# Eight high-half weight copies moved from ScalarE to GpSimd in a fused attention and expert kernel

## What was changed

Units 48 to 55 get their high halves from GpSimd, in pairs: after the scales of group 0, after its routing, after the scales of group 1 and after its routing. ScalarE keeps units 56 to 63 and makes some of them one step earlier; the low halves of units 48 to 55 move to other steps. ScalarE's wait for expert 6's load goes to GpSimd, and ScalarE waits for the low half of unit 55 before unit 56.

```diff
-HIGH_AT = {8: (48,), 9: (49,), 12: (50,), 13: (51,), 16: (52,), 17: (53,), 18: (54,), 20: (55,), 21: (56,), 23: (57,),
-           24: (58,), 25: (59,), 27: (60,), 28: (61,), 29: (62,), 30: (63,)}
-LOW_AT = {10: (48, 49), 14: (50, 51), 18: (52, 53), 19: (54,), 22: (55, 56), 24: (57,), 25: (58,), 26: (59,), 28: (60,),
+POOL_HIGHS = ((48, 49), (50, 51), (52, 53), (54, 55))
+HIGH_AT = {20: (56,), 22: (57,), 23: (58,), 24: (59,), 26: (60,), 28: (61,), 29: (62,), 30: (63,)}
+LOW_AT = {11: (48, 49), 13: (50, 51), 15: (52, 53), 18: (54, 55), 22: (56,), 24: (57,), 25: (58,), 26: (59,), 28: (60,),
           29: (61,), 30: (62,)}
...
+            def highs(units):
+
+                pool.wait_ge(w_late, 32)
+                for n in units:
+                    split_by(pool, n - 1 if n == NEARLY * NW else n - GAP)
+                    nc.gpsimd.tensor_scalar(w_split[:, n * 2 * D:n * 2 * D + D], wall[:, (n + GAP) * D:(n + GAP + 1) * D],
+                                            WSCALE, 1.0, ALU.mult, ALU.mult).then_inc(high_done, 1)
+
             for g in range(2 * NTURN):
                 scale(seq, g, g % 2)
+                if g < len(POOL_HIGHS) // 2:
+                    highs(POOL_HIGHS[2 * g])
                 if g >= 2:
                     renumber(seq, g // 2 - 1, g % 2)
                 route(g, g % 2)
+                if g < len(POOL_HIGHS) // 2:
+                    highs(POOL_HIGHS[2 * g + 1])
...
                 for n in HIGH_AT.get(k, ()):
-                    if n == NEARLY * NW:
-                        act.wait_ge(w_late, 32)
+                    if n == (E - 1) * NW:
+                        split_by(act, n - 1)
                     if n >= (E - 1) * NW:
                         act.wait_ge(w_last[n % NW], 16)
                     high(n)
```

## What the kernel has to compute

```python
x = x + attention(layernorm(x), ctx)          # softmax(q k^T / sqrt(512)) v, with Wq, Wk, Wv, Wo and biases
h = layernorm(x)                              # 4096 x 512
idx = argmax(softmax(h @ Wg + bg))            # one of E = 8 experts
y = gelu(h @ W1[e] + b1[e]) @ W2[e] + b2[e]   # W1, W2: 8 x 512 x 512
out = x + y[e = idx]
```

## Where the time went without the edit

| | |
|---|---|
| median of 3 runs | 446.81 us |
| lowest, highest | 444.45, 450.92 us |
| profiled execution: time, span | 449.43 us, 447.6 us |
| mean granted clock | 0.975 |
| busy in the span | PE 404.5 us (90%), DVE 318.3 us (71%), ACT 248.7 us (56%), POOL 238.9 us (53%) |
| POOL waits for DVE `slot_index`, 133 to 205 us | 18.1 us, 6 times |
| ACT waits for DVE `neg_row_max`, 133 to 205 us | 13.1 us, 9 times |

### Profiler output for the unedited kernel

The page is one execution under the profiler, slowest core; times in us unless marked ns, Lnnn a source line. Parts: engine busy times, 40 slices in busy tenths (PEclk is TensorE's granted clock), DMA queues, the critical chain, the costliest instruction groups (busy, mean ns, idle before and its releaser), DMA issues.

```text
span 447.6 us, 8711 instructions
## 1 busy us (share of the span) xinstructions
PE 404.5 (90%) x2035; PEld 222.6 (50%) x2035; DVE 318.3 (71%) x654; ACT 248.7 (56%) x568; POOL 238.9 (53%) x309
## 2 busy tenths in 40 slices
PE   6989999997999997888796999999999998999980
PEld 2566665465777766555342444444444443444430
DVE  0276648797577876968879578787869877888650
ACT  1251116678888886666463765556556555555630
POOL 5004926501048786386668247665656564677740
PEclk9999999999999998997999999999999999999996
DMA  7999799922636678237698699887988888888610
GB/s 255 229 376 399 269 393 374 387 83 76 257 96 189 190 224 296 70 121 205 177 267 239 161 277 259 242 258 213 277 229 252 229 236 248 245 251 260 184 50 0
DMA packets 77965, 101.18 MB, mean 226 GB/s; under 512 B 9057, under 2 KB 49005, under 8 KB 76134
## 3 DMA queue, kind: packets, MB, share of 16 engines
q1 hardware_dynamic: 69646, 80.74, 60.7%
q0 software_dynamic: 6400, 19.65, 12.0%
q10 hardware_dynamic: 1880, 0.31, 0.4%
HBM read 70.80 MB, written 31.28 MB: 228 GB/s over the span
## 4 chain that ended last, share of the span: by engine, by line
PE 50%; DVE 14%; DMA 14%; issue 6%; ACT 5%; SPq 4%; POOL 3%; ACTq 0%; DVEq 0%; POOLq 0%
PE bank L1552 17%; PE bank L1555 8%; PE bank L1503 5%; PE bank L1487 4%; DMA hidden_blocks<-work 4%; PE bank L1339 4%; PE bank L1394 3%; DVE expert_weights L1025 3%; DMA work<-hidden_blocks 3%; DMA routed_rows<-work,slot_index 2%; PE bank L1479 2%; DMA expert_weights<-in_x 2%; ACT expert_weights L787 2%; DMA expert_weights<-in_L_ffn_W 2%; SPq L546 1%
## 5 line engine op out<-in xcount | busy, mean ns | idle before, releaser
L1552 PE MATMUL bank<-expert_weights 128*128 x312 | 73.8, 379 | 5.8 <-DVE expert_weights L1169 5.0
L1552 PE MATMUL bank<-expert_weights,ey_bias_split_then_geluT 128*128 x312 | 75.4, 385 | 3.9 <-DVE ey_bias_split_then_geluT L1245 3.9
L740 POOL DMA_INDIRECT out_x<-keys_values_then_rows_b x39 | 41.4, 1061 | 69.1 <-DVE keys_values_then_rows_b L1251 64.3
L922 ACT ACTIVATE work<-work,b_columns 128x128 f32<-128x128 f32 x148 | 47.3, 390 | 22.1 <-DVE work L1240 16.0
L1240 DVE STREAM_TRANSPOSE work<-work 128x512 f32<-128x512 f32 x37 | 42.5, 1149 | 21.4 <-DMA work<-hidden_blocks 21.3
L916 ACT ACTIVATE work<-bank 128x512 f32<-128x512 f32 x37 | 22.1, 596 | 58.2 <-PE bank L1555 52.1
L1552 PEld LDWEIGHTS bank<-expert_weights 128*128 128x128 f16 x312 | 30.5, 98 | 45.0 <-issue 11.2
L1552 PEld LDWEIGHTS bank<-expert_weights,ey_bias_split_then_geluT 128*128 128x128 f16 x312 | 30.8, 99 | 41.9 <-issue 7.7
L787 ACT ACTIVATE expert_weights<-expert_weights 128x512 f16<-128x512 f32 x56 | 33.9, 624 | 26.0 <-DVE expert_weights L1025 19.1
L734 POOL TENSOR_TENSOR keys_values_then_rows_b<-keys_values_then_rows_b 128x512 f32<-128x512 f32 x31 | 43.2, 1393 | 8.2 <-POOL keys_values_then_rows_b L726 8.2
L703 POOL DMA_INDIRECT routed_rows<-work,slot_index x32 | 32.9, 1029 | 26.9 <-DVE slot_index L1114 19.1
(11 more groups left out here) (206 smaller groups left out, 723.7 us busy)
## 6 DMA issues: line engine op xcount, KB each, us to landing
expert_weights<-in_L_ffn_W SPq DMA_DIRECT2D x14, 1024.0 KB, 10.1
keys_values_then_rows_b<-routed_rows SPq DMA_DIRECT2D x39, 258.0 KB, 3.7
hidden_blocks<-work SPq DMA_DIRECT2D x37, 256.0 KB
work<-hidden_blocks SPq DMA_DIRECT2D x37, 256.0 KB, 3.7
expert_weights<-in_x SPq DMA_DIRECT2D x16, 512.0 KB, 9.4
expert_weights<-in_x SPq DMA_DIRECT2D x24, 256.0 KB, 3.1
work<-routed_rows SPq DMA_DIRECT2D x72, 64.0 KB
key_bias_then_xn<-routed_rows SPq DMA_DIRECT2D x68, 64.0 KB
```

Source lines behind the costliest of these rows:

```text
L740: pool.indirect_dma_start(out_rows, ids_of, rrow[t.buf][:, 0:D], None, bounds_check=T - 1, oob_is_err=False).then_inc(out_sent[t.buf], 16)
L922: nc.scalar.activation(hid_turned_of(t)[:, P * c:P * (c + 1)], hid_turned_of(t)[:, P * c:P * (c + 1)], ACT.Gelu, bias=b1_cols[:, :, :].rea ...
L1552: mm(o, a[:, c, :], w_split[:, bass.ds(first + (2 * c + h) * D, D)], start=(c == 0 and h == 0 and not begun), stop=False)
```

## Forecast, written ahead of the run

Mid-loop, TensorE was taken to set the time at 2.83 us a step; 3.5 us from GpSimd's later scales plus 2.8 us from ScalarE's earlier wait made +6.3 us, less some overlap: 452.5 us, range 448.5 to 457.

## Measured

Run time went up by 2.6%.

The changed kernel takes 459.51 us (median of 10 runs, 457.19 to 465.95) against 447.77 us of the kernel before measured with it. The ratio is 1.0265, with a 95% interval of 1.0217 to 1.0312: about 12 us slower, twice the forecast and outside its range. Ratios leave out executions more than 1.5% above the fastest of their kernel, the medians don't, so the two can differ by some tenths of a per cent. The profiled execution took 460.5 us, its span is 458.8 us.

What follows compares the result with a forecast made beforehand.

Steps and rivals of the forecast that it cites:

- GpSimd's later scales: Attention loop, copies ahead of the scales and routing: second pair about +1.3 us, third +0.9, fourth +1.3; sum 3.5 us.
- ScalarE's earlier wait for the last expert's first chunk: Step 20 instead of 21: the transfer comes no earlier, so TensorE loses one step of work under the wait, +2.8 us.
- +2.8 us, perhaps with a lower clock behind the longer pause: TensorE at ScalarE's wait in step 20: one step of work lost, 2.8 us; the lower clock got no number.
- GpSimd's scales on the path: Group 1's scales start at 139.87 us without idle; picks end 143.87, rank product starts 143.93: under 0.1 us of slack.
- The first pair is free: First pair of copies, 0.62 us each, falls into GpSimd's 3.4 us before the first routing and costs nothing.
- ScalarE's relief: Mid-loop, eight copies of 0.62 us, 5 us, leave ScalarE and shorten nothing by themselves, as TensorE sets the time.
- The discount for overlap: Whole kernel: some taken off the +6.3 us sum for waits that overlap, giving 452.5 us.

Runs made afterwards that it cites:

- the pair of kernels where nothing waits long for unit 56: Changed kernel and kernel before, each with unit 56 in step 22, its low half in step 23, units 57 to 60 in their old steps: 451.45 and 445.14 us.

## Afterwards

### Why the prediction was wrong

The prediction named two losses, 3.5 us by GpSimd's later scales and 2.8 us by ScalarE's earlier wait for the last expert's first chunk, and took a little off for overlap: 452.5 us. Measured were 459.51 us, 2.65% above the kernel before. Both losses are there. The second was sized at half: its stretch lost 5.6 us, 3.3 of them by TensorE's longer pause and most of the rest by steps at the low clock, to which the prediction gave no number. That is the main cause of the outcome.

**The main cause: unit 56 one step earlier.** Unit 56 is the last expert's first chunk, and ScalarE's copy of it waits for a transfer. In the kernel before, with ScalarE making all copies and only the steps of some changed (unit 56 in step 20 instead of 21, units 57 to 60 one step earlier), the kernel took 457.22 us, 2.3% slower. In the changed kernel, with these units put back where they were and all copies left on GpSimd, it took 452.74 us, 1.3% above the kernel before (0.1 to 2.5%) instead of 2.65%; with unit 56 one more step later, in step 22, it took 451.45 us, 1.0% above. So the earlier step costs 2.3% without GpSimd's copies and about 1.3% beside them, and GpSimd's copies cost about 1.3% with the old step and 0.4% more with the new one. These shares come from separate measurements with intervals of 1 to 2.4 points, so they are rough.

The transfer itself does not come later in the loop. The SyncE queue began to issue the chunks at 164.66 us before the change and at 169.44 us after, but that is 9.1 and 8.5 us behind the third group's rank product, which itself comes 5.4 us later (155.53 and 160.90 us). ScalarE's copy started 7.5 and 7.35 us behind the issue. ScalarE only reaches the wait with one step less of work done.

**The step that failed: "+2.8 us, perhaps with a lower clock behind the longer pause".** The pause itself was read rightly. TensorE stood for 1.94 us before and for 5.21 after, 3.3 us more. What was left without a number was the clock. Behind the long pause the granted clock was 0.50 for all of step 22 and 0.61 over step 23, so these two steps took 5.34 and 4.41 us where a step at the high clock takes 2.83: 4.1 us beside the pause. The trace of the kernel before had one such stretch (granted clock 0.64 over 4.20 us behind the pause of 1.94 us), and the row of ScalarE's wait, from which the 2.8 us were read, doesn't show it. With pauses of 1.33 and 1.69 us, in a kernel that moved only the first pair of copies to GpSimd and in the changed one with unit 56 in step 21, the next step took 2.89 us both times, at a granted clock of 1.00. So of the four traces with the old placement two pay the low clock (the other is the kernel before with GpSimd delayed, whose pause was 2.22 us) and two don't, and both traces with the new one, with and without GpSimd's copies, pay it over two steps. Against the four traces without a drop, 13.07 to 13.95 us from the fourth to the fifth rank product, the changed kernel's 22.53 us are 8.6 to 9.5 more.

The prediction also had nothing for units 57 to 60, which moved one step earlier together with unit 56. Unit 59's copy then waits 1.68 us for the low half that frees its memory, TensorE waits 1.61 us for ScalarE, and its four transposes take 1.04 us instead of 0.64. Both kernels with these earlier steps have that pause; no other does. In both the fifth to the sixth rank product take 15.0 us, in the other six 13.0 to 14.5. How much of the loss is unit 56's and how much theirs was not measured apart; by these marks most of it is unit 56's.

The Trainium skill, "TensorE: Matmul & The Clock Gate", "What's actually happening", says that a gate lets half the pulses through when the array has been idle and puts the cold clock at 1.2 GHz. The two levels are those of the rows here: 0.50 over step 22, and 1.00 over the same stretch in the kernel that moved only the first pair. The Trainium skill, same page, "HAM oscillation — how this bites in real kernels", prices the penalty as the throttled time times one half; by that rule step 22 would lose an estimated 2.67 us of its 5.34, and the trace shows 2.51 (5.34 less 2.83).

**GpSimd's scales on the path: right in kind, too small in size.** The prediction said that the picks of the second group had under 0.1 us of slack and that every copy ahead of the scales would show in full. The path is the one named: VectorE waits 1.83 us for GpSimd's logits and TensorE 1.75 us for the picks in both groups. A kernel with no copies moved, in which GpSimd only runs two scratch operations of 2.13 us together ahead of the scales of each of these two groups, lost 4.4 us from the first to the fourth rank product and 0.8% in all. So GpSimd's time in these places is the cause, and neither the moved low halves nor a conflict between the two engines is needed. The size forecast, 3.5 us, was too small. From the first to the second rank product the changed kernel lost 1.7 us and from the second to the third 3.2, together 4.9. The regain behind them was 1.1 us. From the first to the fourth product the kernels with the four pairs take 39.8 to 40.5 us, those with nothing there 35.6 to 36.0: 3.8 to 5.0 us are left. Two things were short. The later pairs take 1.48 to 1.51 us instead of the first pair's 1.24, as their second copy needs a low half that VectorE is only finishing (this reason is read from the order of the rows, not tried), and ahead of the three later pairs GpSimd stands for 0.75, 0.83 and 0.28 us until VectorE has written the low halves that free the memory.

**The first pair is free: right.** With only units 48 and 49 on GpSimd, in its wait before the first routing, the kernel took 446.86 us, ratio 1.0011 (0.997 to 1.0052). That shows also that ScalarE's relief is worth nothing for two copies, as the prediction said of all eight; for all eight it was not tried apart.

**The discount for overlap: mostly wrong, and partly open.** About half a microsecond was taken off the sum for waits that overlap. End to end, the copies on GpSimd cost 6.3 us in the pair of kernels where nothing waits long for unit 56 (451.45 against 445.14 us), and the earlier step of ScalarE's copies alone costs 10 us (2.3%). Their sum is above the 12 us of the change, so some 4 us overlap, or lie within the intervals, which are 4 to 6 us wide. Which waits absorb them was not isolated.

### What to carry to other kernels

An in-order engine that waits for a transfer should meet the wait as late as its result allows. Moving such an instruction one slot earlier in a pipelined loop, only because the slot has come free, bought nothing here, as the transfer starts on its own condition, and it cost the step of work that used to run under the wait. When TensorE's pause grows by some microseconds, put a number on the steps behind it at half clock too: two of them here, 4.1 us, against 3.3 us of added pause. And an engine that is 53% busy over the span can be on the path in one stretch: ask where its output is next awaited, not how busy it is.

### What was not expected of the hardware

Pauses of TensorE of under 2 us can be followed by the low clock, and the length of the pause alone does not tell which. Behind the pause of 1.94 us (kernel before) the four transposes took 1.09 us instead of 0.63 at once. Behind 2.22 us (GpSimd delayed) they still took 0.63, and the mixing product of the same step took 2.05 us instead of 1.10. Behind 1.61 us, at the later place, the changed kernel was slow at once, while the kernel with only ScalarE's copies moved still had 0.63 us for the transposes behind an equal 1.61 us and slowed in the matmuls that follow. Behind 1.33 and 1.69 us in the same place (first pair alone; changed with unit 56 in step 21) nothing slowed. The row below, from TensorE's timeline of the kernel with GpSimd delayed, is the pause of 2.22 us. Two kernels that wait at the same place so differ by 3 us in that stretch (16.97 and 13.80 us between the same two products), 0.6 us of it the pause itself. What decides between them stays open.

```profile
180.41 0.63 PE L1483 MATMUL bank<-identity,key_bias_then_xn 128*128 128x128 f32 x4 [2.22 <-ACT work L857]
```
